# Turning the normalised rows of three layers by DMA transpose instead of by TensorE in a six-layer graph network

## The diff under test

In layers 3, 4 and 6 the steps `T`, `Th` and `Tl` go away. In their place ScalarE makes the high part of the normalised rows in their own layout, from `work` to `p_hi` (`xh`), GpSimd makes the low part in `p_lo` (`xl`), and two DMA transposes for each pair bring them to `hT_hi` and `hT_lo` (`dx`, SyncE queue); the projections wait for both (`rows_ready`). The factor 2^8 that `Th` and `Tl` multiplied in comes into the normalisation of layers 1, 3, 4 and 6, through the variance (`UNIT`). Layers 1, 2 and 5 keep their turns on TensorE. The host lays x, adj and its transpose out so that a load of a pair is one run of memory for each partition. The lists of steps are ordered anew on all engines.

```diff
+TURNED = (2, 3, 5)
 # (in the list of SyncE)
+ "... ldw.10.0 dx.2.0 ldw.9.0 ldw.12.0 dx.2.1 ldr.3.0 ldr.2.0 dx.2.2 ldw.11.0 dt00.2.0 dt10.2.0 dt02.2.0 dt12.2.0 dt01.2.0 dt11.2.0 dx.2.3 "
+ "dt00.2.1 ... dt11.2.1 dx.3.0 ldw.13.0 dt11.2.2 ... dt00.2.2 dx.3.1 ldt.0.3 dt10.2.3 ... dt02.2.3 dx.3.2 ldr.4.0 dx.3.3 "
+ "ldw.14.0 ldw.15.0 ldw.16.0 ldr.5.0 ldw.17.0 dx.5.0 ldw.18.0 dx.5.1 dx.5.2 dt00.5.0 ... dt10.5.0 dx.5.3 dt00.5.1 ..."
...
+        h_turned = [sem(f"h_turned{p}") for p in range(PAIRS)]
...
+        def by_chunk(t, p):
+
+            return t[:, p, 0, :].rearrange("p (c j d) -> p j c d", c=C, j=J)
...
-                    nc.sync.dma_start(x_cur[:, p, :, :], x[pair].rearrange("j i d -> i j d")).then_inc(x_loaded[p], 16)
+                    nc.sync.dma_start(x_cur[:, p, :, :].rearrange("i j d -> i (j d)"), x[p]).then_inc(x_loaded[p], 16)
...
+                elif kind == "dx":
+
+                    sp.wait_ge(done["xh"], nth["xh", s, p])
+                    sp.wait_ge(done["xl"], nth["xl", s, p])
+                    for t, part in ((hT_hi, p_hi), (hT_lo, p_lo)):
+                        nc.sync.dma_start_transpose(t[:, p, :, :, :].rearrange("q c j i -> q (c j) i"), part[:, p, 0, :]
+                                                    ).then_inc(h_turned[p], 16)
...
                     last = nc.gpsimd.tensor_scalar(var_e[:, p, :], mv[:, p, :, 1],
-                                                   LN_EPS if kind == "xv" else L0_EPS * (SA * SH) ** 2, None, ALU.add)
+                                                   LN_EPS if kind == "xv" else L0_EPS * (SA * SH) ** 2,
+                                                   UNIT if kind == "xv" else 1.0, ALU.add, ALU.mult)
...
+                elif kind == "xl":
+
+                    gp.wait_ge(done["xh"], nth["xh", s, p])
+                    last = nc.gpsimd.tensor_tensor(by_chunk(p_lo, p), work[:, p, :, :].rearrange("p j (c d) -> p j c d", c=C),
+                                                   by_chunk(p_hi, p), ALU.subtract)
+                    last.then_inc(done["xl"], 1)
...
-                    v.wait_ge(done["T"], nth["T", s, p])
+                    v.wait_ge(done["xl" if s in TURNED else "T"], nth["xl" if s in TURNED else "T", s, p])
...
+                elif kind == "xh":
+                    act.wait_ge(done["ln"], nth["ln", s, p])
+                    last = hi_part(by_chunk(p_hi, p), work[:, p, :, :].rearrange("p j (c d) -> p j c d", c=C), 1.0)
+                    last.then_inc(done["xh"], 1)
...
-                    last = hi_part(flat3(hT_hi[:, p, :, :, :]), of("T", s, p)[:, 0:J * D], SH)
+                    last = hi_part(flat3(hT_hi[:, p, :, :, :]), of("T", s, p)[:, 0:J * D], 1.0 if s in NORMED else SH)
...
+            def rows_ready(s, p):
+
+                if s in TURNED:
+                    pe.wait_ge(h_turned[p], 32 * (TURNED.index(s) + 1))
+                else:
+                    pe.wait_ge(done["Tl"], nth["Tl", s, p])
...
                 elif kind in ("ml", "mr", "q", "k"):
-                    pe.wait_ge(done["Tl"], nth["Tl", s, p])
+                    rows_ready(s, p)
                     last = project_T(kind, s, p)
```

More of the change, by code:

```diff
@@ L314, in build @@
         psum = ctx.enter_context(nc.psum_tensor("psum", [P, BANKS, BANK], F32))
-        done = {kind: sem(f"{kind}_done") for kind in TOTAL if kind not in ("ldx", "lda", "ldt", "ldw", "ldb", "ldr", "st0", "st1") and not kind.startswith("dt")}
+        done = {kind: sem(f"{kind}_done") for kind in TOTAL if kind not in ("ldx", "lda", "ldt", "ldw", "ldb", "ldr", "st0", "st1") and kind[:2] not in ("dt", "dx")}
         x_loaded = [sem(f"x_loaded{p}") for p in range(PAIRS)]
@@ L372, in _ @@
             for kind, s, p, _ in steps_in("sync"):
-                pair = slice(p * J, p * J + J)
                 if kind == "ldx":
-                    nc.sync.dma_start(x_cur[:, p, :, :], x[pair].rearrange("j i d -> i j d")).then_inc(x_loaded[p], 16)
+                    nc.sync.dma_start(x_cur[:, p, :, :].rearrange("i j d -> i (j d)"), x[p]).then_inc(x_loaded[p], 16)
                 elif kind == "lda":
-                    nc.sync.dma_start(adj_s[:, p, :, :], adj[pair].rearrange("j i k -> i j k")).then_inc(adj_loaded[p], 16)
+                    nc.sync.dma_start(adj_s[:, p, :, :].rearrange("i j k -> i (j k)"), adj[p]).then_inc(adj_loaded[p], 16)
                 elif kind == "ldw":
@@ L383, in _ @@
                 elif kind == "ldt":
-                    nc.sync.dma_start(lower[:, p, :, :], adj_T[pair].rearrange("j i k -> i j k")
+                    nc.sync.dma_start(lower[:, p, :, :].rearrange("i j k -> i (j k)"), adj_T[p]
                                       ).then_inc(adj_T_loaded[p], 16)
@@ L597, in _ @@
                     last = nc.vector.scalar_tensor_tensor(
-                        out=flat3(hT_lo[:, p, :, :, :]), in0=of("T", s, p)[:, 0:J * D], scalar=SH,
+                        out=flat3(hT_lo[:, p, :, :, :]), in0=of("T", s, p)[:, 0:J * D], scalar=1.0 if s in NORMED else SH,
                         in1=flat3(hT_hi[:, p, :, :, :]), op0=ALU.mult, op1=ALU.subtract)
@@ L1107 @@
     shared = {"weights": weights, "biases": biases, "rows": rows, "beta": a["L1_gnn_beta"].reshape(1, 1)}
-    in_maps = [{"x": np.ascontiguousarray(a["x"][c * B:(c + 1) * B]),
-                "adj": np.ascontiguousarray(a["adj"][c * B:(c + 1) * B]),
-                "adj_T": np.ascontiguousarray(T(a["adj"][c * B:(c + 1) * B])), **shared} for c in range(CORES)]
+    by_pair = lambda t: np.ascontiguousarray(t.reshape(PAIRS, J, P, -1).transpose(0, 2, 1, 3).reshape(PAIRS, P, -1))
+    in_maps = [{"x": by_pair(a["x"][c * B:(c + 1) * B]), "adj": by_pair(a["adj"][c * B:(c + 1) * B]),
+                "adj_T": by_pair(T(a["adj"][c * B:(c + 1) * B])), **shared} for c in range(CORES)]
     nc = bacc.Bacc("TRN2", target_bir_lowering=False, num_devices=CORES)
```

## What the kernel has to compute

```python
h = maximum(layernorm(x), 0); x = x + L0(h, adj)   # layers 1, 2: softmax(h h^T), masked by adj; three products per layer
h = maximum(layernorm(x), 0); x = x + L1(h, adj)   # layer 3: 12 heads, q, k, v; scores masked by adj
h = maximum(layernorm(x), 0); x = x + L2(h, adj)   # layers 4, 5: m_left, m_right, h_lin; exp(u) * adj; layer norm, relu
h = maximum(layernorm(x), 0); x = x + L3(h, adj)   # layer 6: 12 heads, q, k, v, adj as bias; output product Wo
```

## The kernel as it stood

| | |
|---|---|
| time, median of 3 runs | 374.57 us (373.84 to 374.86) |
| the profiled execution: its time, and the span of its slowest core | 377.8 us, 376.1 us |
| TensorE (PE) busy in the span | 333.5 us, 89% |
| VectorE (DVE) | 278.0 us, 74% |
| ScalarE (ACT) | 265.8 us, 71% |
| GpSimd (POOL) | 242.2 us, 64% |
| DMA queue of the loads, stores and transposes | 38.4% of 16 engines' span |

### One profiled run, no edit

How to read it: one execution, slowest core, us unless ns; L and a number is a source line. 1 busy time by engine, 2 the same in 40 slices (tenths; PEclk the granted TensorE clock), 3 DMA queues, 4 the chain that set the end, 5 groups by cost and what they waited for, 6 DMA issues and landing times. The chain is left out here.

```text
span 376.1 us, 9146 instructions; the slowest of 8 cores (369.6 to 376.1 us)
## 1 busy us (share of the span) xinstructions
PE 333.5 (89%) x3440; PEld 246.9 (66%) x3440; DVE 278.0 (74%) x911; ACT 265.8 (71%) x585; POOL 242.2 (64%) x285
## 2 busy tenths in 40 slices
PE   0799999999999788799799999999998799876686
PEld 0566666666667566578587788788777487754454
DVE  3577787886686886787486756858668989998675
ACT  2586586755453799999865549777764889979920
POOL 4135767558898889898957513345556779665770
PEclk9999999999999999899899999999999899989989
DMA  7952444032000018495854203050200007784964
GB/s 175 248 145 64 169 125 128 2 97 80 0 2 0 3 25 185 57 186 81 127 86 85 64 3 125 2 167 3 64 0 2 3 0 110 107 127 84 145 131 146
DMA packets 59036, 31.53 MB, mean 84 GB/s; under 512 B 51696, under 2 KB 56048, under 8 KB 58992
## 3 DMA queue, kind: packets, MB, share of 16 engines
q1 hardware_dynamic: 58992, 30.95, 38.4%
HBM read 16.79 MB, written 1.57 MB: 49 GB/s over the span
## 5 line engine op out<-in xcount | busy, mean ns | idle before, releaser
L954 PE MATMUL psum<-w_hi,hT_hi 128*128 128x384 f16 x264 | 86.7, 329 | 2.2 <-DVE max_h L746 2.0
L955 PE MATMUL psum<-w_lo,hT_hi 128*128 128x384 f16 x264 | 86.7, 328 | 0.0
L956 PE MATMUL psum<-w_hi,hT_lo 128*128 128x384 f16 x264 | 86.7, 328 | 0.0
L954 PE MATMUL psum<-hT_hi,w_hi 128*128 128x256 f16 x288 | 79.9, 277 | 2.2 <-DVE max_h L746 1.6
L955 PE MATMUL psum<-hT_lo,w_hi 128*128 128x256 f16 x288 | 79.7, 277 | 0.0
L956 PE MATMUL psum<-hT_hi,w_lo 128*128 128x256 f16 x288 | 79.5, 276 | 0.0
L540 POOL TENSOR_TENSOR p_lo<-work,p_hi 128x768 f16<-128x768 f32 x24 | 41.9, 1748 | 39.2 <-ACT p_hi L802 39.2
L546 POOL TENSOR_TENSOR er<-scores,er 128x512 f16<-128x512 f32 x48 | 55.4, 1171 | 16.6 <-ACT er L802 16.4
L925 ACT ACTIVATE scores<-scores,max_h 128x128 f32<-128x128 f32 x192 | 59.5, 391 | 0.2
L617 DVE SCALAR_TENSOR_TENSOR work<-psum,row 128x768 f32<-128x768 f32 x36 | 34.1, 950 | 12.6 <-PE psum L956 8.1
L982 PE MATMUL psum<-ident,work 128*128 128x128 f32 x168 | 26.3, 297 | 18.8 <-ACT work L813 15.0
(11 more groups left out here) (123 smaller groups left out, 867.8 us busy)
## 6 DMA issues: line engine op xcount, KB each, us to landing
stage_w<-weights SPq DMA_DIRECT2D x19, 576.0 KB, 4.3
x_cur<-x SPq DMA_DIRECT2D x4, 384.0 KB, 7.4
out<-work SPq DMA_DIRECT2D x8, 192.0 KB, 2.0
row<-rows SPq DMA_DIRECT2D x2, 576.0 KB, 8.3
row<-rows SPq DMA_DIRECT2D x1, 960.0 KB, 6.3
eT<-er SPq DMA_TRANSPOSE x48, 3.3
adj_s<-adj SPq DMA_DIRECT2D x4, 128.0 KB, 6.9
lower<-adj_T SPq DMA_DIRECT2D x4, 128.0 KB, 6.8
```

What stands on the lines that cost most here:

```text
L954: nc.tensor.matmul(dst, lhs[0], rhs[0], start=first, stop=False)
L955: nc.tensor.matmul(dst, lhs[0], rhs[1], start=False, stop=False)
L956: return nc.tensor.matmul(dst, lhs[1], rhs[0], start=False, stop=last)
```

## Expected

TensorE was taken to bound the kernel where layers 3 and 4 begin, but not layer 6. The terms -9.5 - 2 + 4 + 3 gave -4.5 us, with 0.5 us more from the loads: 369.5 us, range 359 to 379 us.

## On the chip

The kernel now needs 2.2% more time.

The changed kernel took 383.6 us (median of 10 runs) against 374.78 us before: a ratio of 1.0224 with a 95% interval of 1.0198 to 1.025, so it is slower, by about 2.2%. In the profiled execution the slowest core's span grew from 376.1 to 381.9 us. These spans differ by 5.8 us and not by 8.8 us, since the profiled execution of the kernel before took 377.8 us, 3.0 us more than that kernel's median.

A forecast was written before the change was run, and what follows sets the result against it.

The forecast's parts named there:

- Twelve new splits: GpSimd, layers 3, 4 and 6: twelve splits of 1.75 us, 21 us in all, counted as 3 us of cost.
- the gain: Layers 3, 4 and 6: 9.5 us from TensorE's freed turns and 2 us from VectorE's freed low parts.
- 7 us of costs: Layers 3, 4 and 6: 4 us for the longer way from rows to operand, 3 us for GpSimd's splits.
- eight turns of layers 3 and 4: TensorE, layers 3 and 4: eight turns at 1.19 us for six transposes, 9.5 us gained, all on the path.
- low parts taken off VectorE in layer 6: VectorE, layer 6: four low parts of 0.96 us, 3.8 us, of which half, 2 us, was counted as gain.
- GpSimd's room: GpSimd, where eight of the twelve splits fall: already busy 18 of 20 us, so 3 us were added.
- The way of a turn: Normalised rows to operand, three entrances: from 2.9 to 6.6 us, about two thirds of the growth covered, 4 us remaining.
- The gain of 0.5 us from the loads: Start of the kernel: loads in one run per partition, counted as a further 0.5 us of gain.
- The way to the other side: GpSimd limits layer 3, DMA queue waits grow in layer 6: about 8 us more, near 378 us; slower given 0.27.

## Looking back

### Why the prediction was wrong

The prediction was a gain of about 5 us, to 369.5 us; the kernel became 8.8 us slower (383.6 against 374.78 us, ratio 1.0224), outside the range that was given.

**The main cause of the loss is GpSimd's new work, which makes up half of it.** Twelve new splits, the low part of the normalised rows, took 1.65 us each, 19.7 us in all. Cut to a rest of 304 ns each in the changed kernel, they took its ratio from 1.0224 down to 1.0111, about 4.2 us. Added alone to the kernel before, with every turn left on TensorE, such splits took it from 374.2 to 385.0 us (ratio 1.0286), though no engine waited for the added splits themselves. What they delay is what stands behind them in GpSimd's list, in layer 3 above all: from the first pair's end of layer 2 to the last pair's end of layer 3 the kernel before took 108.9 us, the changed one 112.6 us, and 109.2 us with the splits cut. The waits of TensorE, VectorE and ScalarE for GpSimd came to 33.7 us before, 55.1 us in the changed kernel and 46.0 us with the splits cut (all medians of the eight cores). The prediction counted the splits rightly and priced them at 3 us; that was too small in both orders of the lists, by little in the new one and by far in the old.

**The step that failed most is the gain.** The prediction set 11.5 us of gain against 7 us of costs: 9.5 us for eight turns of layers 3 and 4 taken off TensorE, all counted as on the path, and 2 us for low parts taken off VectorE in layer 6. No run shows this gain. With the splits cut and the low parts not turned at all, so that most of both costs was gone, the kernel still took 376.5 us, 0.66% more than before. This holds for the gain less what the new order of the lists may cost; the two were not parted. Three things in the step were wrong, or not as read:

- Its size. The 1.19 us for six transposes was the one slow turn of twelve; in the same trace the other eleven took 0.82 to 0.87 us, the eight of layers 3 and 4 6.8 us together.
- Its place. TensorE was read as busy 19.8 and 19.9 of 20 us in two stretches, from 100 and from 160 us. But three of the eight turns, at 123.6, 138.1 and 150.7 us, stood in the stretches between, where it was busy 16.4 and 15.9 of 20 us.
- What took its room. The twelve turns had taken 10.5 us of TensorE, yet its busy time fell only from 333.5 to 330.9 us: the rest of the work took about 7.9 us more. The mean granted clock in the slowest core's span fell from 0.977 to 0.955; the lower level of 1.2 GHz held, for instance, in parts of the stretches from 140 to 160 and from 180 to 200 us (0.83 and 0.76), where TensorE was busy 14.4 and 17.1 of 20 us, after 16.3 and 14.3 us in the stretches ahead of them. Idle time grew by 8.4 us on top.

Most of the lower clock does not go with the splits: in the mean of all cores it was 0.986 in the kernel before, 0.958 in the changed one, and still 0.961 with the splits cut and 0.960 with the low part's transposes gone as well, when the loss was down to 1.11% and 0.66%. How much of that rest is the clock's was not isolated.

**GpSimd's room was read from two stretches.** It was seen to be busy 18 of 20 us where the eight splits of layers 3 and 4 would fall. Between 100 and 200 us it was busy 87.3 us in the kernel before and 89.0 us in the changed one, although six new splits, 9.9 us, fell there: the new work took the place of old work, and from 200 to 220 us GpSimd was busy 16.9 us where it had been busy 9.3 us.

**The way of a turn was sized too short, but its cost was not.** The prediction had 6.6 us from normalised rows to operand, with the two transposes issued together. They are issued one after the other on SyncE, 1.21 and 1.27 us, and a transpose lands 2.8 to 2.9 us in the median, 4.6 us in the turn that was followed, after its issue begins: that turn, in layer 4, took 8.8 us. That most of it would be covered by other pairs' work held, thanks to the new order: TensorE waited 3.1 us in all for these transposes, where it waited 35.3 us, and the kernel took 417.3 us, when the same turns were put into the order of before. Issuing the high part's transpose ahead of the split changed nothing that could be measured (1.0203 against 1.0224), so that a way shorter by about a microsecond is not what made the cut of the splits pay.

**Layer 6 became longer, where a gain was forecast.** Its four low parts went from VectorE and 2 us were counted for them. From the last pair's end of layer 5 to the end of the span, the changed kernel took 66.2 us and the kernel before 63.0 us (medians of the eight cores). With the splits cut it stayed at 65.6 us, so this part of the loss is not the splits'.

**The gain of 0.5 us from the loads** was not tried by itself. The first pair's end of layer 2 came at 101.1 us instead of 99.5 us, with the cores of both kernels overlapping and the new order of all lists mixed in; no gain shows.

**The way to the other side was half right.** The prediction's rival, with 378 us and little weight, was that GpSimd becomes the limit of layer 3 and that the DMA queue's waits grow in layer 6. The first is what happened, at 383.6 us; layer 6 did become longer, but no run shows that the DMA queue made it so.

**What stays open.** With the splits cut, 1.11% of loss remained, and with the low part's transposes gone as well 0.66% (1.004 to 1.0092). It lies in layer 6, 65.6 and 65.9 us against 63.0 us. With the new order and the turns put back on TensorE, layer 6 took 65.1 us too, which points at the order; but no run tried layer 6's order by itself. Also, the splits alone cost more in the old order (2.9%) than their cut gave back in the new one (1.1 points), so that a price for "GpSimd's split" holds only for one order.

### What to carry to other kernels

Before work is moved off the busiest engine, look at the engine that receives it in the very stretches where it lands. Here it was busy about 18 of 20 us in some of them, and the new work stood in a fixed list ahead of steps that others wait for. Of such work, 22.8 us more cost 10.8 us in one order of the lists, and 16 us less gave back 4.2 us in the other. Look also at the busiest engine in each stretch where its work is freed, and not only in its fullest ones: time freed on an engine that then waits for another is no gain, and here TensorE's granted clock fell as well, from 0.986 to 0.958. A turn by DMA has to be priced with its serial issue, here 1.2 us for each transpose, and it needs an order in which the first user comes later.

### What had not been expected of the hardware

VectorE and GpSimd held one another up. VectorE's timeline of the changed kernel (start, us, engine, line, operation):

```profile
145.79 2.31 DVE L587 SCALAR_TENSOR_TENSOR w_lo<-stage_w,w_hi 128x1152 f16<-128x1152 f32 x1
148.02 1.86 DVE L741 SCALAR_TENSOR_TENSOR s_bias<-adj_s,beta_c,s_bias 128x256 f32<-128x256 f32 x1
```

GpSimd's timeline in the same stretch:

```profile
143.90 2.99 POOL L565 TENSOR_TENSOR er<-scores,er 128x512 f16<-128x512 f32 x2
147.58 2.02 POOL L541 TENSOR_TENSOR p_lo<-work,p_hi 128x768 f16<-128x768 f32 x1 [0.69 <-ACT p_hi L821]
```

The operation on s_bias, 468 to 481 ns in the kernel before, took 1.86 us and ended 0.3 us after GpSimd's split did, which itself took 2.02 us instead of 1.64; the split of a weight ahead of it took 2.31 us, where the mean of its kind is 1.44. All of these VectorE operations read two tiles from SBUF, the on-chip memory. The Trainium skill ("SBUF — State Buffer", section "SBUF: two separate sides") says that a VectorE instruction with two SBUF inputs and a GpSimd instruction that reads SBUF share a pair of ports that one of them holds for its whole length. The trace agrees, if roughly: an operation of 0.47 us took 1.86 us. The same is seen where the split itself was moved to VectorE: 558 ns in the median and 2,168 ns at the longest. It is a side effect here and not the main cause: such delays of VectorE's operations with two tiles in SBUF come to about 2 us in the kernel before, 4 to 5 us in the changed one and under 2 us with the splits cut (estimates: each operation's length less the usual one of its shape, summed over a core's trace).
